# Opening the feed-forward work two attention steps earlier, with the last five attention tiles one by one between its first products

**Profile.** How to read it: one execution, slowest core, us unless ns; L and a number is a source line. 1 busy time by engine, 2 the same in 40 slices (tenths; PEclk the granted TensorE clock), 3 DMA queues, 4 the chain that set the end, 5 groups by cost and what they waited for, 6 DMA issues and landing times.

```text
span 453.2 us, 18887 instructions
## 1 busy us (share of the span) xinstructions
PE 425.3 (94%) x7202; PEld 333.8 (74%) x7202; DVE 351.7 (78%) x1457; ACT 218.5 (48%) x613; POOL 245.0 (54%) x465
## 2 busy tenths in 40 slices
PE   6999999999999999998878989887999999999996
PEld 6888999988888888886545556555576777667774
DVE  6788888876777667766556588776799999999994
ACT  1223444444544454443477777766344444444442
POOL 6756666666555655555566567775244333443331
PEclk9999999999999999999599999999899999999999
DMA  5886333345445568443246554300000000000000
GB/s 145 262 234 188 100 99 99 99 136 146 114 138 152 157 181 248 149 120 73 70 144 179 154 166 120 96 6 3 1 19 18 13 20 17 18 20 13 19 19 24
DMA packets 50409, 45.09 MB, mean 99 GB/s; under 512 B 3792, under 2 KB 42384, under 8 KB 50192
## 3 DMA queue, kind: packets, MB, share of 16 engines
q1 hardware_dynamic: 49920, 43.79, 33.9%
q10 hardware_dynamic: 400, 0.10, 0.1%
HBM read 31.19 MB, written 10.58 MB: 92 GB/s over the span
## 4 chain that ended last, share of the span: by engine, by line
PE 87%; DVE 4%; issue 3%; ACT 3%; DMA 2%; POOL 0%; SPq 0%; ACTq 0%; DVEq 0%
PE psum L1065 8%; PE psum L1052 6%; PE psum L935 6%; PE psum L1053 6%; PE psum L864 6%; PE psum L865 6%; PE psum L966 5%; PE psum L987 4%; PE psum L1041 4%; PE psum L1006 4%; PE psum L1049 3%; PE psum L931 3%; PE psum L1012 3%; PE psum L915 3%; PE psum L946 3%
## 5 line engine op out<-in xcount | busy, mean ns | idle before, releaser
L483 POOL TENSOR_TENSOR arena<-arena,half 128x1 f32<-128x1 f32 x32 | 17.5, 548 | 78.3 <-DVE arena L829 78.3
L864 PE MATMUL psum<-arena 128*128 128x129 f32 x256 | 49.8, 276 | 0.2 <-DMA arena<-piece_scratch 0.2
L865 PE MATMUL psum<-arena 128*128 128x129 f32 x256 | 49.5, 274 | 0.0
L726 DVE SCALAR_TENSOR_TENSOR arena<-row_sb,arena,psum 128x128 f32<-128x128 f32 x128 | 36.8, 382 | 15.4 <-PE psum L935 15.4
L477 POOL TENSOR_TENSOR arena<-arena 128x512 f32<-128x512 f32 x32 | 33.5, 1047 | 25.5 <-issue 11.9
L429 POOL TENSOR_TENSOR arena<-arena,half 128x1 f32<-128x1 f32 x32 | 17.5, 548 | 50.3 <-DVE arena L685 50.3
L506 ACT ACTIVATE pos_st<-psum 128x512 f32<-128x512 f32 x32 | 19.1, 597 | 52.8 <-PE psum L966 52.8
L1065 PE MATMUL psum<-w_sb,arena 128*128 128x128 f32 x320 | 41.1, 275 | 1.7 <-ACT arena L585 1.7
L1065 PEld LDWEIGHTS psum<-w_sb,arena 128*128 128x128 f32 x320 | 38.4, 192 | 3.4 <-ACT arena L585 2.2
L864 PEld LDWEIGHTS psum<-arena 128*128 128x128 f32 x256 | 40.4, 198 | 0.4 <-DMA arena<-piece_scratch 0.4
L865 PEld LDWEIGHTS psum<-arena 128*128 128x128 f32 x256 | 38.7, 191 | 0.0
(11 more groups left out here) (149 smaller groups left out, 1226.7 us busy)
## 6 DMA issues: line engine op xcount, KB each, us to landing
arena<-in_ctx_main SPq DMA_DIRECT2D x32, 512.0 KB
pos_scratch<-pos_st SPq DMA_DIRECT2D x32, 256.0 KB, 3.0
pos_sb<-pos_scratch SPq DMA_DIRECT2D x64, 128.0 KB, 2.9
k_blk<-k_all SPq DMA_DIRECT2D x64, 32.0 KB
out_x<-x_all SPq DMA_DIRECT2D x32, 64.0 KB, 1.5
pos_sb<-in_mask SPq DMA_DIRECT2D x1, 1028.0 KB, 5.0
arena<-piece_scratch SPq DMA_DIRECT2D x64, 9.1 KB
w_sb<-in_weights SPq DMA_DIRECT2D x1, 964.0 KB, 6.6
```

What stands on the lines that cost most here:

```text
L726: dve.scalar_tensor_tensor(t_sb[:, slot, b, :], ROW("xbv"), g_sb[:, slot, b, D:GW], t_bank[:, b * D:(b + 1) * D], ALU.mult, ALU.add).then_ ...
L864: mm(o, c_sb[:, slot, b, 0, 0:D], c_sb[:, slot, b, 0, :], start=n == 0, stop=False)
L865: mm(o, c_sb[:, slot, b, 1, 0:D], c_sb[:, slot, b, 1, :], start=False, stop=False)
```

**Timings so far.**

| what | value |
|---|---|
| median of three runs | 457.12 us (454.56 to 457.88) |
| the profiled execution: its own time, its span | 455.03 us, 453.2 us |
| TensorE matmul busy | 425.3 us, 94% of the span |
| VectorE busy | 351.7 us, 78% |
| GpSimd busy | 245.0 us, 54% |
| ScalarE busy | 218.5 us, 48% |
| TensorE's share of the chain that ended last | 87% |
| mean granted clock | 0.981 |

**Task.**

```python
x = x + xattn(layernorm(x), ctx)
# self-attention, T = 32 tokens, 16 heads of 8
score = (content_score + rel_shift(pos_score)) / sqrt(8)
attn = softmax(score)
x = x + (attn @ v) @ Wout.T + bout            # on layernorm(x)
# feed-forward
xf = layernorm(x)
logits = xf @ router_w + router_b             # 8 experts
gates = softmax(logits where among the top 2, else -inf)
routed = silu(xf @ w1[e]) * (xf @ w3[e]) @ w2[e]
x = x + sum_e gates[e] * routed[e] + sum of the 2 shared experts, the same form
```

**Modification.**

`FEED` goes from 34 to 32, so on all engines the first feed-forward steps stand two attention steps earlier. On TensorE and ScalarE the regular order ends after attention step 32; then a hand-written list, `turn`, holds what is left of the last five attention tiles, one piece at a time, between the feed-forward pieces of tiles 0 to 2, up to the down product of tile 0. From feed step 4 on the regular loop goes on. On VectorE the last normalisations and residual additions of attention are put at given places inside the feed steps 2, 3 and 4. The pieces themselves are moved into small functions (`scores`, `context_turned`, `summed` and so on) that take the tile's number; the arithmetic and the buffers are the same. TensorE's former guards at the first feed step (all scores added, all transposed weights copied out of PSUM) become waits inside `turn`, ahead of the products that write to those banks.

```diff
 POOL_HEADS = 3
-FEED = TILES + 2
+FEED = TILES
+TURN = 4
...
 
+            def keep_context(t):
+                act.wait_ge(cnt_ps, t + 1)
+                if t >= 2:
+                    act.wait_ge(a_ps, t - 1)
+                act.activation(cnt[:, t % 2, :], cnt_ps_t, ACT.Copy).then_inc(cnt_done, 1)
...
-            merged(cross, POS_AT + 1, attend, MERGE, 5, feed, FEED, 5)
+            def keep_hidden(t):
+                act.wait_ge(ht_ps, t + 1)
+                if t >= 2:
+                    act.wait_ge(f_ps, t - 1)
+                act.activation(ht[:, t % 2, 0:512], bank[3][:, :], ACT.Copy)
+                act.activation(ht[:, t % 2, 512:FF], bank[6][:, P:2 * P], ACT.Copy).then_inc(ht_done, 1)
+
+            def activate(t):
+                if t >= 2:
+                    act.wait_ge(h_done, t - 1)
+                    act.wait_ge(sgg_done, t - 1)
+                act.wait_ge(dz_done, t + 1)
+                act.activation(th[:, t % 2:t % 2 + 1], dz[:, t % 2:t % 2 + 1], ACT.Tanh, scale=0.5).then_inc(th_done, 1)
+                act.wait_ge(shared_ps, t + 1)
+                act.activation(sg[:, t % 2, FR:FF], bank[2 + 2 * (t % 2)][:, EXPERTS:EXPERTS + FS], ACT.Silu)
+                act.wait_ge(w1_ps, t + 1)
+                act.activation(sg[:, t % 2, 0:FR], bank[0][:, :], ACT.Silu).then_inc(sg_done, 1)
+
+            def keep_normal(t):
+                act.wait_ge(x3t_ps, t + 1)
+                if t >= 2:
+                    act.wait_ge(w3_ps, t - 1)
+                act.activation(x3t[:, t % 2, :], bank[6][:, 0:P], ACT.Copy).then_inc(x3t_done, 1)
+
+            def turn():
+
+                keep_normal(0)
+                attend(TILES + 1, TILES + 1, lambda k: TILES + 1 - k < TILES)
+                activate(0)
+                keep_context(TILES - 3)
+                keep_normal(1)
+                keep_context(TILES - 2)
+                activate(1)
+                keep_normal(2)
+                keep_hidden(0)
+                keep_context(TILES - 1)
+                activate(2)
+                keep_normal(3)
+
+            def feed(i):
+                if 0 <= i - 3 < TILES:
+                    keep_hidden(i - 3)
+                if i - 1 < TILES:
+                    activate(i - 1)
+                if i < TILES:
+                    keep_normal(i)
+
+            merged(cross, POS_AT + 1, attend, MERGE, 1)
+            turn()
+            for i in range(TURN, TILES + 3):
+                feed(i)
 
...
 
+            def normalise(t):
+                slot = t % 2
+                dve.wait_ge(o_ps, t + 1)
...
+
+            def residual(t):
+                dve.wait_ge(a_ps, t + 1)
+                dve.wait_ge(xb_done, t + 1)
+                dve.tensor_tensor(at(x_all, t), a_ps_t, at(x_all, t), ALU.add).then_inc(x_att, 1)
+
...
                 if on(5):
                     dve.wait_ge(f_ps, i - 4)
                     dve.tensor_tensor(at(x_all, i - 5), bank[5][:, 0:D], at(x_all, i - 5), ALU.add).then_inc(x_out, 1)
+                if is_step(i, 4):
+                    residual(TILES - 2)
                 if on(1):
                     if on(3):
                         dve.wait_ge(x3t_ps, i - 2)
...
                     dve.tensor_tensor(cmp_eq[:, slot], cmp_eq[:, slot], W("lower").rearrange("p (a b) -> p a b", a=EXPERTS), ALU.mult).then_inc(eql_done, 1)
+                if is_step(i, 4):
+                    residual(TILES - 1)
                 if on(3):
                     dve.wait_ge(w3_ps, i - 2)
                     dve.wait_ge(sgg_done, i - 2)
...
                     dve.tensor_tensor(cmp_gt[:, slot], cmp_gt[:, slot], cmp_eq[:, slot], ALU.add).then_inc(cmp_done, 1)
+                if is_step(i, 2):
+                    normalise(TILES - 2)
+                if is_step(i, 3):
+                    residual(TILES - 3)
                 if on(0):
                     dve.wait_ge(x_att, i + 1)
                     dve.bn_stats(st3[:, slot, :], at(x_all, i)).then_inc(st3_done, 1)
...
                     dve.wait_ge(mv3_done, i + 1)
                     dve.tensor_scalar(ve3[:, slot:slot + 1], mv3[:, slot, 1:2], 1.0, EPS, ALU.mult, ALU.add).then_inc(ve3_done, 1)
+                if is_step(i, 2):
+                    normalise(TILES - 1)
                 if on(2):
                     dve.wait_ge(side_done, i - 1)
                     dve.wait_ge(th_done, i - 1)
...
-            merged(cross, 9, attend, MERGE + 2, 6, feed, FEED - 1, 5)
+                if is_step(i, 2):
+                    residual(TILES - 4)
+
+            merged(cross, 9, attend, MERGE + 2, 2, feed, FEED - 1, 5)
 
...
+            def context_turned(t, added):
+
+                if t >= 1:
+                    pe.wait_ge(cnt_done, t)
+                else:
+                    pe.wait_ge(k_done, TILES)
+                    pe.wait_ge(q_done, TILES)
+                pe.wait_ge(cn_done, t + 1)
+                if added:
+                    pe.wait_ge(x_att, added)
+                nc.tensor.transpose(cnt_ps_t, cn[:, t % 2, :], ident).then_inc(cnt_ps, 1)
+
+            def weights_turned(t):
+                pe.wait_ge(e_done, t + 1)
+                if t >= 1:
+                    pe.wait_ge(et_done, t)
+                pe.wait_ge(p_done, min(t + 2 + MERGE - POS_AT, TILES))
+                for g in range(HG):
+                    last = nc.tensor.transpose(et_ps_t[:, g // 2, (g % 2) * P:(g % 2) * P + P], e_sb[:, t % 2, g * P:(g + 1) * P], ident)
+                last.then_inc(et_ps, 1)
+
+            def projected(t, kept):
+
+                pe.wait_ge(cnt_done, kept)
+                if t >= 1:
+                    pe.wait_ge(x_att, t)
+                mm(a_ps_t, cnt[:, t % 2, :], W("awo"), start=True, stop=True).then_inc(a_ps, 1)
+
+            def summed(t):
+                pe.wait_ge(et_done, t + 1)
+                pe.wait_ge(vblk_pool, POOL_HEADS * (t + 1))
+                pe.wait_ge(vblk_act, t + 1)
+                pe.wait_ge(v_done, min(t + 3 + MERGE - 4, TILES))
+                if t >= 1:
+                    pe.wait_ge(cn_done, t)
+                for g in range(HG):
+                    for b in range(BT):
+                        last = mm(o_ps_t[S * b:S * b + S, g * OW:(g + 1) * OW], et[:, t % 2, g, S * b:S * b + S],
+                                  v_blk[:, t % 2, b, g, :], start=True, stop=True)
+                last.then_inc(o_ps, 1)
+
...
-            merged(cross, POS_AT, attend, MERGE, 6, feed, FEED, 3)
...
+            def normal_turned(t):
+                pe.wait_ge(x3_done, t + 1)
+                nc.tensor.transpose(bank[6][:, 0:P], x3[:, t % 2, :], ident).then_inc(x3t_ps, 1)
+
+            def shared_up(t):
+                pe.wait_ge(x3t_done, t + 1)
+                if t >= 2:
+                    pe.wait_ge(h_done, t - 1)
+                mm(bank[2 + 2 * (t % 2)][:, 0:SW], x3t[:, t % 2, :], W("shared"), start=True, stop=True).then_inc(shared_ps, 1)
+
+            def routed_up(t):
+                if t >= 1:
+                    pe.wait_ge(sg_done, t)
+                mm(bank[0][:, :], x3t[:, t % 2, :], W("w1"), start=True, stop=True).then_inc(w1_ps, 1)
+                mm(bank[1 + 6 * (t % 2)][:, :], x3t[:, t % 2, :], W("w3"), start=True, stop=True).then_inc(w3_ps, 1)
+
+            def hidden_turned(t):
+                pe.wait_ge(h_done, t + 1)
+                if t >= 1:
+                    pe.wait_ge(ht_done, t)
+                for c in range(4):
+                    nc.tensor.transpose(bank[3][:, c * P:(c + 1) * P], hh[:, t % 2, c * P:(c + 1) * P], ident)
+                pe.wait_ge(x3t_done, cap(t + 3))
+                nc.tensor.transpose(bank[6][:, P:2 * P], hh[:, t % 2, 4 * P:FF], ident).then_inc(ht_ps, 1)
+
+            def down(t):
+                if t >= 1:
+                    pe.wait_ge(x_out, t)
+                for c in range(CHUNKS):
+                    last = mm(bank[5][:, 0:D], ht[:, t % 2, c * P:(c + 1) * P], W("w2")[:, c * D:(c + 1) * D],
+                              start=(c == 0), stop=(c == CHUNKS - 1))
+                last.then_inc(f_ps, 1)
+
+            def turn():
+
+                pe.wait_ge(et_done, TILES - 1)
+                normal_turned(0)
+                context_turned(TILES - 4, TILES - 5)
+                pe.wait_ge(late_weights_in, 16)
+                pe.wait_ge(sc_done, TILES)
+                shared_up(0)
+                weights_turned(TILES - 1)
+                projected(TILES - 5, TILES - 3)
+                summed(TILES - 2)
+                routed_up(0)
+                pe.wait_ge(et_done, TILES)
+                normal_turned(1)
+                summed(TILES - 1)
+                context_turned(TILES - 3, TILES - 4)
+                pe.wait_ge(cn_done, TILES)
+                shared_up(1)
+                projected(TILES - 4, TILES - 2)
+                routed_up(1)
+                context_turned(TILES - 2, TILES - 3)
+                projected(TILES - 3, TILES - 1)
+                normal_turned(2)
```

(124 more changed lines are left out.)

**After the run.** The edit saved 0.66% of the run time.

| | before | after |
|---|---|---|
| median of 20 runs | 458.02 us (454.56 to 461.37) | 454.79 us (452.91 to 457.71) |
| ratio after / before, 95% interval | | 0.9934 [0.9916, 0.9952], which is 3.0 us less (2.2 to 3.9) |
| profiled execution: its own time, its span | 455.03 us, 453.2 us | 454.47 us, 452.7 us |

The forecast was 455.3 us, 0.4% faster; measured was 0.66% faster.

What follows compares the result with a forecast made beforehand. TensorE was taken to bound the feed stage, so only the transition could gain: a ceiling of about 4 us less 2.2 us of new waits gives 1.8 us. 457.12 less 1.8 is 455.3 us, range 452.5 to 457.9.

Steps and rivals of the forecast that it cites:

- The load would be covered: Attention-to-feed transition: tile 0's products (about 2 us) lie beside the Silu load (1.28 us), removing most of a 1.13 us wait.
- The clock was worth 1.4 us: Transition on TensorE: reduced clock makes the first w1 pair take 1.84 us, later 1.02; with neighbours some 1.4 us winnable.
- New waits would cost 2.2 us: Transition: about 1 us idle at tile 1's shared product, about 1.2 us for a hidden transpose and a projection behind ScalarE.
- The ceiling of about 4 us: Most that could be won between the last full score group and the first down product, 20.1 us apart.
- The shared product of tile 1: On TensorE in the transition: must wait until VectorE normalises the last attention tile, about 1 us idle.
- the hidden transpose named in the forecast: Tile 0's last hidden transpose waits behind ScalarE's activations and copies; with the second last attention tile's projection about 1.2 us.
- TensorE is the bound of the feed stage: Feed-forward stage: TensorE busy 19.96 of 20 us between 380 and 400 us; none of its 32 steady steps changes.
- The slower outcome: Transition: exposed round trips and longer clock fall add two or three microseconds, about 459.5 us; slower by over 1% 0.05.

**Why the prediction was right, and what it missed.**

**The main cause.** In the old order ScalarE loaded the Silu function (1.28 us) in the drain of attention, ahead of a copy that TensorE needed, while TensorE had nothing else to do. TensorE waited 1.13 us, its granted clock then fell to half (1.2 of 2.4 GHz) for 3.4 us in one trace and 6.8 us in another, and the first feed products ran at almost twice their time (w1 pair 1.84 and 1.91 us, otherwise 1.02 us). The change puts the w1 and w3 products of tile 0 beside that load; the clock stays at 1.00, and from the last score group to the first down product it is 18.4 us instead of 20.1 and 21.3 us. The load is shown as the cause by taking it out: with Silu and Tanh replaced by Exp, so that there is no load, the old order kept its clock at 1.00 and was 2.0 us faster (ratio 0.9957 [0.9934, 0.9980]), and VectorE's first addition of a feed-forward output to `x`, which the rest of the stage hangs on, came 20.1 us after the last scores, as in the new order (before: 22.1 and 23.4 us). In the new order the same edit left the trace as it was (18.44 against 18.43 us).

What the two products stand in front of in the new order is another wait. With them moved behind the last weighted sum of attention, TensorE waited 1.27 us for VectorE's normalisation of tile 30, which ended 0.44 us after the load; the transition was 1.3 us longer, and no gain over before was left that could be measured (ratio 0.9999 [0.9968, 1.0030]; the changed kernel itself was not timed on the chip of that run). So the gain hangs on the place of these products, but what they have to cover there is the new order's own wait for VectorE, which ends later than the load.

The page "TensorE: Matmul & The Clock Gate" of the Trainium skill says in Part 1 that the clock is either whole or half and follows how busy TensorE has been; the per-microsecond windows agree, with 1.00 and 0.50 and mixtures only where it turns. The page "ScalarE: Activation LUTs" of the Trainium skill gives 1283 ns for the load and about 1380 ns for a drain on top ("What ACT_TABLE_LOAD costs"). The trace of the changed kernel has the 1.28 us; the drain it does not show, since the next function starts at 316.79 us, right behind a load that began at 315.50 us.

**The load would be covered: right.** The prediction said that the products of tile 0 would lie beside the load and most of the 1.13 us wait would go. It went. That the same products would also have to cover VectorE's normalisation of tile 30 it did not say.

**The clock was worth 1.4 us: too small.** This is the term that was mis-sized. It was taken from one trace with a short low stretch, whose clock itself makes it 1.7 us; 1.65 us of gain is what that trace shows, and 2.9 us is what a second trace of the same kernel shows. The times ask for 3.0 us (2.2 to 3.9). The granted clock averaged over runs on one chip fits: 0.976 before and 0.982 after, on mean spans of 455.7 and 453.1 us, forgoes 10.9 and 8.2 us of TensorE's time, a difference of 2.7 us, as large as the gain measured there. This is a weak check: the mean also holds the falls in other stages, and among the runs of the kernel before alone 1 us more forgone goes with only about 0.4 us more span. In all, 1.8 us of gain was forecast and 3.0 us measured.

**The clock by itself.** With nine empty matmul calls (products of no use, into an unused bank) in the waits of the old order the clock held in both traces and TensorE's transition was as short as after (18.56 and 18.58 us), but the time fell by only 0.6 and 1.8 us in two measurements (ratios 0.9986 [0.9956, 1.0016] and 0.9960 [0.9932, 0.9989]), against 2.7 us for the changed kernel beside the second. Holding the clock is thus a part of the gain, by the traces 1.3 to 2.6 us to VectorE's first output. The rest, some 0.7 us (20.8 against 20.2 us), is the load itself: it still holds up the projection behind the filled wait, and taking the load out of the old order brought both distances down by 0.7 us more (17.82 and 20.08 us). How the 3.0 us split between the two is not settled more closely than that.

**New waits would cost 2.2 us: about right in all, wrong in place.** The ceiling of about 4 us took off all idle time (its two named terms, 2.1 us idle and 1.4 us of clock, make 3.5 us; some 0.4 us of waiting behind 320 us stands in the trace as well), and 2.2 us was put back. Measured, TensorE's waits in the transition add up to 2.7 us before and 2.8 us after, so 2.8 us of idle time where 2.2 us was forecast, and none was saved. The shared product of tile 1 waited 0.63 us (forecast 1.0 us); VectorE had normalised the last attention tile by 318.54 us and ScalarE's copy of the input ended at 318.63 us, so the copy came last, by 0.1 us. Two projections waited 0.37 and 0.45 us for ScalarE's copies, the first down product 0.28 us for the last residual addition, and the hidden transpose named in the forecast did not wait. Waits that are split up cost as much idle time as one long one; what they did not cost here is the clock.

**TensorE is the bound of the feed stage: wrong, without harm to the sum.** TensorE looks full there (19.97 of 20 us), but most steps take 4.01 us, and TensorE alone needs 3.94 us. The timeline of VectorE in the old order with the nine empty calls shows who sets the pace: the layer normalisation (L783) of one step starts 4.01 us after that of the step ahead, with VectorE's operations nearly back to back between them, and the gated product (L806) that TensorE's transposes need ends at 334.60 us:

```profile
332.21 0.98 DVE L783 TENSOR_SCALAR arena<-x_all,arena 128x128 f32<-128x128 f32 x1
...
333.92 0.68 DVE L806 TENSOR_TENSOR arena<-psum,arena 128x512 f32<-128x512 f32 x1
...
336.22 0.98 DVE L783 TENSOR_SCALAR arena<-x_all,arena 128x128 f32<-128x128 f32 x1
```

The timeline of TensorE there has the transposes at the next moment, 334.66 us:

```profile
334.66 0.66 PE L1045 MATMUL psum<-w_sb,arena 128*128 128x128 f32 x4
```

In the changed kernel a first step of 4.04 us is followed by four of 3.93 or 3.94 us, and after that 4.01 us is the common step there too: VectorE has a lead of a few tenths, and uses it up. From its first output addition to its last it takes 121.5 to 122.0 us in every kernel tried, in either order, so the gain does not lie in the feed stage; what counts is how soon VectorE gets to that first addition, and TensorE's first down product is an incomplete measure of it.

**The slower outcome** (every single tile exposing a round trip, with the clock falling longer) did not come: the longest wait after is 0.63 us and the clock is 1.00.

**What to carry to other kernels.**

Where one stage drains into the next, look for the single wait after which the clock falls, and put products of the next stage beside it; the total idle time need not fall for the kernel to gain (2.7 and 2.8 us here). A stretch whose clock fell in one trace is sized by several traces, since its length varies (3.4 and 6.8 us here). When moving work brings a wait back, look which engine ended it before naming the cause: here a function load on ScalarE (ended 315.53 us) and a normalisation on VectorE (315.97 us) lay side by side, and the second was the one waited for. And where TensorE reads as full, check its step against its own sum: here 4.01 against 3.94 us gave away that VectorE set the pace.

**What the runs showed of the hardware that was not expected.**

The clock fell by half after a drain whose longest single wait was 1.13 us, and stayed there through 3 and 5 us of fully busy windows; in the new order with the two products moved, a single wait of 1.27 us left it at 1.00 in the one trace there is. So the longest gap does not decide alone.

In the feed stage VectorE's normalisation (128x128, one fp32 input tile) takes 0.98 us, in the drain 0.34 us (shortest 335 ns, median 982 ns). In steady steps of the kernel before it starts at 337.85 us and ends at 338.83 us, while GpSimd's gating multiply runs from 337.71 to 338.75 us, that is, it ends as that one ends. That is 0.64 us of VectorE's 4.01 us step; it was not tested apart.
